# Cross-attention of a Perceiver block: both batches of a pair scored side by side, transposed together, and multiplied with their values one period later

**Profile.** The page is one execution under the profiler, slowest core; times in us unless marked ns, Lnnn a source line. Parts: engine busy times, 40 slices in busy tenths (PEclk is TensorE's granted clock), DMA queues, the critical chain, the costliest instruction groups (busy, mean ns, idle before and its releaser), DMA issues. The chain is left out here.

```text
span 2741.0 us, 49758 instructions
## 1 busy us (share of the span) xinstructions
PE 2593.9 (95%) x21072; PEld 2113.8 (77%) x21072; DVE 1208.3 (44%) x2175; ACT 845.0 (31%) x1803; POOL 839.3 (31%) x573
## 2 busy tenths in 40 slices
PE   4899999999999998999999999994879999989999
PEld 3777777777777777888888888872668888868887
DVE  6355555555555555333223333236543444352333
ACT  2133333333333334333333333332113223321110
POOL 3643434434344341101101110103423333334222
PEclk9899999999999999999999999996999999999999
DMA  4211111111111111000000000004532332332002
GB/s 175 81 33 39 34 52 34 50 37 34 52 34 50 36 43 54 24 9 32 24 9 32 24 24 16 1 1 173 187 137 108 123 123 92 116 138 69 31 0 92
DMA packets 70574, 166.28 MB, mean 61 GB/s; under 512 B 21600, under 2 KB 22112, under 8 KB 63200
## 3 DMA queue, kind: packets, MB, share of 16 engines
q1 hardware_dynamic: 61040, 109.89, 11.9%
q0 software_dynamic: 9408, 54.53, 5.6%
HBM read 142.91 MB, written 26.21 MB: 62 GB/s over the span
## 5 line engine op out<-in xcount | busy, mean ns | idle before, releaser
L604 POOL TENSOR_TENSOR sin_b<-sin_b,sin_k 128x512 f32<-128x512 f32 x128 | 199.0, 1555 | 516.0 <-DVE sin_b L1063 516.0
L109 PE MATMUL proj<-ctx_hi,wk_hi 128*128 128x512 f32 x512 | 211.2, 413 | 9.9 <-DVE ctx_lo L1048 9.9
L109 PE MATMUL proj<-wv_hi,ctx_hi 128*128 128x512 f32 x512 | 212.0, 414 | 0.0
L627 POOL TENSOR_TENSOR c_rms_inv<-c_mean_sq,neg_half 128x4 f32<-128x4 f32 x32 | 32.3, 1008 | 583.7 <-DVE c_mean_sq L1150 583.7
L109 PE MATMUL proj<-xt_hi,w_qk_hi 128*128 128x512 f32 x512 | 203.0, 397 | 1.0 <-DVE xt_lo L1217 1.0
L109 PE MATMUL proj<-ctx_hi,wk_lo 128*128 128x512 f32 x512 | 201.8, 394 | 0.0
L109 PE MATMUL proj<-ctx_lo,wk_hi 128*128 128x512 f32 x512 | 200.3, 391 | 0.0
L109 PE MATMUL proj<-wv_lo,ctx_hi 128*128 128x512 f32 x512 | 200.1, 391 | 0.0
L109 PE MATMUL proj<-xt_hi,w_qk_lo 128*128 128x512 f32 x512 | 199.8, 390 | 0.0
L109 PE MATMUL proj<-wv_hi,ctx_lo 128*128 128x512 f32 x512 | 199.8, 390 | 0.0
L109 PE MATMUL proj<-xt_lo,w_qk_hi 128*128 128x512 f32 x512 | 199.4, 389 | 0.0
(11 more groups left out here) (268 smaller groups left out, 6372.2 us busy)
## 6 DMA issues: line engine op xcount, KB each, us to landing
ctx_raw<-in_ctx_main_dram SPq DMA_DIRECT2D x32, 1024.0 KB, 5.6
w_qk_raw<-in_w_qk_dram SPq DMA_DIRECT2D x8, 1024.0 KB, 4.8
w_raw<-in_w_dram SPq DMA_DIRECT2D x8, 1024.0 KB, 4.8
idle_w<-in_w_dram SPq DMA_DIRECT2D x32, 256.0 KB, 3.2
x_res<-in_x_dram SPq DMA_DIRECT2D x4, 1024.0 KB, 10.9
queries_dram<-queries SPq DMA_DIRECT2D x16, 256.0 KB, 2.0
q_pair<-queries_dram SPq DMA_DIRECT2D x32, 128.0 KB, 5.3
w_v_raw<-in_w_v_dram SPq DMA_DIRECT2D x8, 512.0 KB, 3.2
```

The lines of the kernel that those rows point to most:

```text
L109: mm = pe.matmul(out, a, b, start=start and n == 0, stop=stop and n == len(passes) - 1)
L604: gp.tensor_tensor(part, part, sin_k[:, 0:TKM].unsqueeze(1).broadcast_to([P, 2, TKM]), ALU.mult)\
L627: gp.tensor_tensor(c_rms_inv[:, :], c_mean_sq[:, :], neg_half[:, 0:GT], ALU.pow).then_inc(c_rms_ready, 1)
```

**Timings so far.**

- median of three runs: 2742.37 us
- the profiled execution's own time, and its span: 2742.78 us, 2741.0 us
- TensorE busy: 2593.9 us (95%)
- VectorE, ScalarE, GpSimd busy: 1208.3, 845.0, 839.3 us
- TensorE busy between 200 and 1000 us: 100% of each stretch, granted clock 1.00
- TensorE busy between 1000 and 1340 us: 332.35 of 340 us, granted clock 0.99

**Computes.**

```python
x = x + xattn(layernorm(x), ctx)   # x (64, 32, 512), ctx (64, 257, 512), 16 heads of 32
#   q, k, v = projections; q, k = rope(q), rope(k)
#   attn = softmax(q k^T / sqrt(32)) over 257 keys; out = (attn v) Wo^T
x = x + diff_attn(layernorm(x))    # 8 heads: softmax(Q1 K1) - lam * softmax(Q2 K2), rms norm, Wo
x = x + routed_ffn(layernorm(x)) + shared_ffn(layernorm(x))
```

**Patch.** Both batches of a pair are scored in one burst of 64 products: the scores of a group of heads fill one bank (two batches of 256 keys). The 257th key is taken out of these: its scores are eight products of their own against a key block that is zero outside its head, and maximum, exponential and sum take it in separately. Maxima and exponentials go by halves (two groups of heads of both batches). The probabilities of a pair are transposed in one burst of 16 into the same four banks, and the values are multiplied one period later in one burst of 128, right ahead of the next pair's scores. So two places of a period, not seven, interrupt the projections. At the seam, the transposes of the normalised rows are put singly between the last projections. The loads and products of lambda move to the second pair. The kernel's projections stay as they are. Removed functions stand above and are left out of the diff.

```diff
...
-    keys = [at(f"keys{i}", [P, KT, 2, TK]) for i in range(2)]
+    keys = at("keys", [P, KT, 2, TKM])
     values = [at(f"values{i}", [P, 4, D]) for i in range(2)]
     q_pair = [at(f"q_pair{i}", [P, KT, 2 * TQ]) for i in range(2)]
     cos_part = [at(f"cos_b{i}", [P, 2 * TKM]) for i in range(2)]
     sin_part = [at(f"sin_b{i}", [P, 2 * TKM]) for i in range(2)]
-    probs = [at(f"probs{b}", [P, RG, TK]) for b in range(2)]
-    probs_t = at("probs_t", [P, RG, 2, P])
+    probs = [at(f"probs{b}", [P, RG, TKM]) for b in range(2)]
+    probs_t = [at(f"probs_t{b}", [P, RG, 2, P]) for b in range(2)]
+    own_head = at("own_head", [P, RG])
+    keys_last = at("keys_last", [P, KT * 2, RG])
+    main_max = at("main_max", [P, 2, RG])
     row_max = at("row_max", [P, 2, RG])
     neg_max = at("neg_max", [P, 2, RG])
     row_sum = at("row_sum", [P, 2, RG])
+    last_above = at("last_above", [P, 2, RG])
+    last_exp = at("last_exp", [P, 2, RG])
+    row_total = at("row_total", [P, 2, RG])
...
+    out_bank = pair_banks[:, 0, :, :].rearrange("p a q -> p (a q)")
+    scores = attention[:, :, :].rearrange("p r (b k) -> p r b k", k=TKM)
+    turned = attention[:, :, :].rearrange("p n (r c q) -> p n r c q", r=2, c=2)
+    heads = pair_banks[:, 1, 0:2, :].rearrange("p a (e b q) -> p (a e) b q", b=2, q=TQ)
+    last_scores = pair_banks[:, 1, 2, 0:2 * RG].rearrange("p (b r) -> p b r", r=RG)
...
-            phase(j, j, True, True, 0, first=True)
+            phase(j, j, 0, first=True)
         with eng.Fori(1, (PAIRS - 2) // 2) as u:
             for j in range(2):
-                phase(u * 2 + j, j, True, True, u)
+                phase(u * 2 + j, j, u)
+        phase(PAIRS - 2, 0, PAIRS // 2 - 1)
...
+            def load_lam(i, a, b):
+                sp.dma_start(lam_in[:, :, :], io[a].partition_broadcast(P)).then_inc(lam_loaded[i], 16)
+                sp.dma_start(lam_k[:, :, :], io[b].partition_broadcast(P)).then_inc(lam_loaded[i], 16)
...
+            def lam_products(i):
+                gp.wait_ge(lam_loaded[i], 32)
+                gp.tensor_tensor(lam_in[:, :, :], lam_in[:, :, :], lam_k[:, :, :], ALU.mult).then_inc(lam_product, 1)
+            def phase(r, par, u, first=False):
+                sines(r)
+                if first and par == 0:
+                    gp.wait_ge(ctx_lo_ready, KT)
+                split_lo(r + 1, 1 - par)
+                if first and par == 1:
+                    lam_products(0)
...
+            def exps(p, half):
+                act.wait_ge(neg_max_ready, 2 * p + half + 1)
+                for r in (2 * half, 2 * half + 1):
+                    for b in range(2):
+                        ins = act.activation(probs[b][:, r, :], scores[:, r, b, :], ACT.Exp, bias=neg_max[:, b, r:r + 1],
+                                             scale=X_SCALE, accum_out=row_sum[:, b, r:r + 1])
+                if half:
+                    ins = act.activation(last_exp[:, :, :], last_above[:, :, :], ACT.Exp, scale=X_SCALE)
                 ins.then_inc(exp_done, 1)
-            def heads_split(p):
-                act.wait_ge(heads_ready, p + 1)
+            def heads_split(v):
+                act.wait_ge(heads_ready, 2 * v + 2)
                 act.activation(heads_hi[:, :, :], heads_t[:, :, :], ACT.Copy).then_inc(heads_hi_ready, 1)
...
+            def probs_out(p):
+                for n in range(4):
+                    b, half = divmod(n, 2)
+                    act.wait_ge(t_done, 4 * p + n + 1)
+                    act.activation(probs_t[b][:, 2 * half:2 * half + 2, :, :], turned[:, n, :, :, :], ACT.Copy).then_inc(pt_ready, 1)
+            for k in range(KT):
+                split_hi(0, k, 0, 1)
+            def phase(r, par, u, first=False):
+                if not first or par:
+                    value_out(r - 1, 3, 1 - par)
                 for k in range(KT):
...
+                    split_hi(r + 1, k, 1 - par, u + 1 + par)
+                if not first or par:
+                    probs_out(r - 1)
+                value_out(r, 0, par)
+                value_out(r, 1, par)
+                exps(r, 0)
+                value_out(r, 2, par)
+                exps(r, 1)
+                if par == 0 and not first:
+                    heads_split(u - 1)
...
             phases(act, phase)
-            phase(PAIRS - 2, 0, True, False, PAIRS // 2 - 1)
+            last = PAIRS - 1
+            value_out(last - 1, 3, 0)
+            probs_out(last - 1)
             act.wait_ge(ctx_lo_ready, 4 * PAIRS)
             c_split_hi(act, "qk", w_qk_raw, w_qk, 0)
-
-            last = PAIRS - 1
+            value_out(last, 0, 1)
+            ln_hi(0, (0,))
+            value_out(last, 1, 1)
+            ln_hi(0, (1,))
+            exps(last, 0)
+            value_out(last, 2, 1)
+            ln_hi(0, (2,))
+            exps(last, 1)
             value_out(last, 3, 1)
...
+            ln_hi(0, (3,))
+            probs_out(last)
...
+            def score(p, par, count):
+                pe.wait_ge(q_loaded[par], 16 * count)
+                pe.wait_ge(k_ready, 4 * p + 4)
+                if not isinstance(p, int) or p > 0:
+                    pe.wait_ge(pt_ready, 4 * p)
+                for b in range(2):
+                    for t in range(KT):
+                        pe.matmul(last_scores[t * TQ:(t + 1) * TQ, b, :], q_pair[par][:, t, b * TQ:(b + 1) * TQ],
+                                  keys_last[:, 2 * t + b, :], start=True, stop=True, tile_position=(0, t * TQ))
                 pe.sem_inc(scores_begun, 1)
-                for t in range(KT):
+                for b in range(2):
+                    for t in range(KT):
+                        for r in range(RG):
+                            rows = slice(r * X_HEAD, (r + 1) * X_HEAD)
+                            mm = pe.matmul(scores[t * TQ:(t + 1) * TQ, r, b, :], q_pair[par][rows, t, b * TQ:(b + 1) * TQ],
+                                           keys[rows, t, b, :], start=True, stop=True, tile_position=(r * X_HEAD, t * TQ))
+                mm.then_inc(s_done, 1)
+            def turn(p):
+                pe.wait_ge(exp_done, 2 * p + 2)
+                for n in range(4):
+                    b, half = divmod(n, 2)
+                    for r in range(2):
+                        for c in range(2):
+                            mm = pe.transpose(turned[:, n, r, c, :], probs[b][:, 2 * half + r, c * P:(c + 1) * P], ident[:, :])
+                    mm.then_inc(t_done, 1)
+            def attend(p, par):
+                pe.wait_ge(v_ready, 4 * p + 4)
+                pe.wait_ge(pt_ready, 4 * p + 4)
+                if not isinstance(p, int) or p > 0:
+                    pe.wait_ge(main_ready, p)
+                for b in range(2):
                     for r in range(RG):
...
+                        for c in range(2):
+                            for t in range(KT):
+                                cols = slice(r * P + t * X_HEAD, r * P + (t + 1) * X_HEAD)
+                                mm = pe.matmul(heads[t * X_HEAD:(t + 1) * X_HEAD, r, b, :], values[par][:, 2 * b + c, cols],
+                                               probs_t[b][:, r, c, t * TQ:(t + 1) * TQ], start=(c == 0), stop=(c == 1),
+                                               tile_position=(0, t * TQ))
                 mm.then_inc(pv_done, 1)
             def output(v):
                 pe.wait_ge(heads_hi_ready, v + 1)
                 pe.wait_ge(heads_lo_ready, v + 1)
-                pe.wait_ge(pt_ready, 8 * v + 8)
-                three_pass(pe, turned[:, :, :, :].rearrange("p a b q -> p (a b q)"),
+                three_pass(pe, out_bank,
                            [((heads_hi[:, k, :], heads_lo[:, k, :]), (wo[0][:, k, :], wo[1][:, k, :])) for k in range(KT)])\
                     .then_inc(wo_done, 1)
...
+            def phase(r, par, u, first=False):
+                project(r, 0, par)
+                if not first or par:
+                    turn(r - 1)
+                project(r, 1, par)
+                if par and not first:
+                    output(u - 1)
+                for m in range(2, 6):
+                    project(r, m, par)
+                if not first or par:
+                    attend(r - 1, 1 - par)
+                score(r, par, u + 1)
+                project(r, 6, par)
+                project(r, 7, par)
...
-            phase(PAIRS - 2, 0, True, False, PAIRS // 2 - 1)
             last = PAIRS - 1
-            score(last, 0, 1, PAIRS // 2)
+            project(last, 0, 1)
+            turn(last - 1)
+            project(last, 1, 1)
+            output(PAIRS // 2 - 2)
+            for m in range(2, 5):
+                project(last, m, 1)
+            pe.wait_ge(x_added, PAIRS // 2 - 1)
+            ln_turn(0, (0,))
+            project(last, 5, 1)
+            attend(last - 1, 0)
+            score(last, 1, PAIRS // 2)
+            pe.wait_ge(ln_lo_ready, 1)
+            ln_turn(0, (1,))
+            project(last, 6, 1)
```

(195 more changed lines are left out.)

97 lines of the change are left out of this document (12 added, 85 removed).

**Predicted.** TensorE was taken to bound the cross-attention. From 2742.4 us, 3.5 for crossings less last-key products, 6 for seam waits and 1 for no idling there were subtracted: about 2732 us, range 2721 to 2742.

**Effect.** The edit saved 1.0% of the run time.

The changed kernel takes 2713.18 us (median of four runs, 2711.98 to 2714.1) against 2741.26 us before: a ratio of 0.9898, with a 95% interval of 0.9885 to 0.991. That is 28 us or 1.0% faster, almost three times the gain forecast, and outside the range.

The account below looks back on a forecast made before the run.

Parts of the forecast that it names:

- The direction and the limit: Cross-attention: TensorE bounds it, with no gap between projections; the change was to make the kernel faster, chance 0.73.
- the term for the crossings: Cross-attention, each pair: seven separate bursts become two, estimated to save 0.2 us a pair in crossings.
- the products of the last keys: Cross-attention scores: eight new products for the last keys, expected to give back about 0.1 us a pair.
- The softmax chain: Cross-attention: exponentials complete some 6 us after the scores end, hidden behind three projections of over 8 us.
- no new wait in the steady part: Steady cross-attention: projections cover both the exponentials and the value copy (ending after about 4.5 us), so TensorE never waits anew.
- The seam to self-attention: Passage from cross-attention to self-attention: waits fall from 7.6 to 2 us, 6 us gained, about 1 more from not idling.

**Why the prediction was wrong.**

**The main cause of the gain is the number of places at which small products interrupt the projections.** The change took them from seven in a period to two. With the bursts split again into eight places, and everything else of the change kept, the kernel took 2741.9 us, against 2713.2 us for the changed kernel and 2741.3 before. Split alone, the value products cost 16.3 us, the transposes 8.5 and the scores 5.3 (15.0, 5.6 and 4.6 us between the same two products of the trace). The changed kernel has costs of its own that these gains also pay for: 0.24 us a pair for the products of the last key, 7.7 us over 32 pairs, and two new waits, 2.1 us.

**The direction and the limit were right.** TensorE sets the pace of the cross-attention, and what it saves there shows up in the time.

**The step that failed was the term for the crossings.** The prediction took 0.2 us a pair for going from seven places to two. The splits cost 15.0 us over 30 pairs, 5.6 over 30 and 4.6 over 31, together 0.84 us a pair for six places, where the change had removed five. The trace between the same two products says the same: 21.3 us were won there, some 8 of them at the seam to self-attention (below); with the 7.7 and the 2.1 us added back, 23 us are left for the places, 0.75 us a pair. The size could be read from the trace of before. Plain products start 0.227 us apart there; the step into a burst of values or scores was 0.32 us and the one between the first two products behind it 0.34, so about 0.2 us for *each* such burst. There were four of them in a pair, two of values and two of scores, and one burst of all is left. The prediction charged the 0.2 us once for a pair. It also set 0.1 us for the products of the last keys, which took 0.24. Splitting a burst cost more than those two steps: the two halves of the value products take 0.70 us each, and the undivided values 1.14 or 1.25 us, in turn from pair to pair.

**What kind of product interrupts makes a difference.** A further place for values cost 0.25 us (0.28 if the two new waits, absent in that run, are added), one for scores 0.15, one for transposes 0.06 (5.6 us over 30 pairs and three places). Transposes use the whole array, as the projections do; values and scores use tiles of it. The Trainium skill says on its page "TensorEngine Tiling (Array Packing)", under Key Properties, that changing the tiling mode drains TensorE. The trace agrees on the way in: a step of 0.32 us into a value burst, and of 0.23 us, the plain one, into a burst of transposes. Behind a burst the first step is slow with either, 0.34 us and 0.32. What a split burst of transposes costs comes mostly from the projection behind it, whose ten steps take 2.31 us in place of 2.27. Bursts of scores have such slow steps behind them too, before and after the change; the reason for them is open.

**The softmax chain stayed hidden, as forecast.** In the trace of the changed kernel the scores have ended by 512.94 us, where the next projection begins. The maximum starts at 513.04, and the last exponential, on VectorE's and ScalarE's timeline:

```profile
513.04 1.22 DVE L1079 TENSOR_REDUCE main_max<-attention 128x4 f32<-128x1024 f32 x1 [3.37 <-PE attention L848]
```

```profile
514.76 0.48 ACT L676 ACTIVATE probs<-attention,neg_max 128x256 f32<-128x256 f32 x1 [3.93 <-DVE last_above L1085]
...
518.86 0.26 ACT L679 ACTIVATE last_exp<-last_above 128x8 f32<-128x8 f32 x1
```

It ends at 519.12, 6.2 us after the scores, where some 6 us had been forecast. TensorE needs it at 521.26. The forecast of no new wait in the steady part held but for 2.1 us in the whole kernel, for which the trace names no engine.

**The seam to self-attention was named and sized rightly.** The prediction gave it 7 us: 6 of waits, and 1 because TensorE does not idle there. The waits fell from 7.6 to 1.6 us. Before, after a wait of 3.5 us and eight transposes, the granted clock fell to 0.50, the lower of TensorE's two levels (1.2 of 2.4 GHz), and stayed there from 1041 to 1047 us; a burst of scores that takes 0.72 us elsewhere took 1.17 there:

```profile
1043.67 1.17 PE L835 MATMUL attention<-keys,q_pair 32*32 32x257 f32 x32 [3.14 <-ACT probs L662]
```

From there to 1047.38 the products took 3.7 us; an estimate from the distances of such bursts in the steady part gives 1.8 us at the full clock, so the clock cost nearly 2 us. In the changed kernel it was 1.00 from 1000 to 1100 us. Turning the rows early is only a part of this: with the rows turned late again and the rest kept, the kernel took 2715.9 us, 2.7 us more. The wait for exponentials stays away there, since both batches are still scored at once.

**Missing in the prediction: the address of a buffer.** Rows of 257 columns had put the second buffer of probabilities, and with it the low halves of the head outputs in the self-attention, 128 bytes further on. The new size moved it back, and each of 32 stages became 0.11 us shorter; two gaps of 128 bytes in the changed kernel restored the old length, 24.65 in place of 24.54 us. That is about 3 us of the 28.

Open are the two new waits in the steady part, and how the last 3 or 4 us of the medians divide: they lie in the feed-forward part, which took from 174.1 to 181.0 us up to its routed half in eight profiles of the same code.

**What to carry to other kernels.**

Where TensorE is full, count the places at which small products on tiles break into a stream of whole-array products, and price each one by the starts on either side: the distance from the last plain product ahead to the second one behind, less the plain steps. Here each place saved was worth 0.15 to 0.25 us a pair for products on tiles and 0.06 us for transposes, with no wait shown for any of it, so a profile that calls the engine 100% busy still hid nearly 1% of the time. Put bursts of different kinds side by side, delay them by a period if their inputs need it, and check that the longer chain behind them still ends before its first reader.

**What was not expected of the hardware.**

- A shift by 128 bytes of the buffer that holds a stationary operand (the low halves of the head outputs) made the 24 output products of a self-attention stage take 0.11 us longer together, 3.2 us over the stretch, with no instruction changed. Which shifts do this wasn't tried beyond the one.
- The products of a projection behind a burst of four transposes start 0.231 us apart and not 0.227, for all ten steps (2.31 us), though nothing is waited for. Behind a burst of scores it is the same (2.30 us before, 2.32 after the change). Behind a burst of values, and nearly so behind the joint burst of 16 transposes, they start 0.227 us apart (2.27 and 2.28 us).
- The undivided value products of a pair take 1.14 and 1.25 us in turn, from one pair to the next, in the whole steady part.
- Sixteen recorded products for the last keys, of only four columns each, cost 0.24 us, over twice the 0.1 us that the prediction had set for them.
